# Zeroing work moved from ScalarE to VectorE, a smaller identity matrix, and the last bias matmul placed earlier, in a recommendation tower on one core

### What is the reference?

```python
e = jnp.stack([tbl_f[ids[:, f]] for f in range(50)], axis=1)      # 512 x 50 x 16
gram = jnp.einsum('bid,bjd->bij', e, e)
z = gram[:, I_IDX, J_IDX]                                         # the 1225 pairs i < j
h = jnp.concatenate([z, dense_ctx], axis=1)                       # + 16 dense features
h = jnp.maximum(h @ W_top1 + b_top1, 0.0)                         # 1241 -> 512
h = jnp.maximum(h @ W_top2 + b_top2, 0.0)                         # 512 -> 256
y = h @ W_top3                                                    # 256 -> 1
```

### Which lines change?

Four things change. The identity that the broadcasts use is cut from 128 to 36 columns and lies within the constants, so its own load is gone. The zeros of `fixed` are written by VectorE (one part ahead of the quotients, the other behind the masks) instead of ScalarE, and the first half of the second buffer of `blocks` is zeroed by VectorE in four pieces between its picks and folds of the first tile, while ScalarE zeroes the other half. VectorE writes `adder`, which sums the parts of the second layer's bias, behind the masks instead of at its start; TensorE waits for it ahead of the first bias instead of ahead of everything. The last tile's bias matmul stands ahead of both parts of `product_x(3)` instead of between them.

```diff
@@ -92,7 +92,7 @@
     return f if f < NS else W + f - NS
 
 
-def build_tower(nc, quotients, ids, ids_t, extra, small, big, w1, w2, b2, w3, consts_in, ident_in, out, *tables):
+def build_tower(nc, quotients, ids, ids_t, extra, small, big, w1, w2, b2, w3, consts_in, out, *tables):
     f32 = mybir.dt.float32
     bf16 = mybir.dt.bfloat16
     i32 = mybir.dt.int32
@@ -113,8 +113,7 @@
 
         ids_sb = sb("ids_sb", [P, TILES * F], i32)
         ids_t_sb = sb("ids_t_sb", [W + PARTS, B], i32)
-        consts = sb("consts", [P, 5 + R + BR])
-        ident = sb("ident", [P, P])
+        consts = sb("consts", [P, 5 + R + BR + W + PARTS])
         table = sb("table", [P, START[NS]])
         table_big = sb("table_big", [P, PARTS, BR * D])
         w1_sb = sb("w1_sb", [P, CH, H1])
@@ -122,7 +121,7 @@
         b2_sb = sb("b2_sb", [3 * W, H2])
         b2_parts = sb("b2_parts", [3 * W, H2], bf16)
         w3_sb = sb("w3_sb", [P, H2])
-        ident_bf = sb("ident_bf", [P, P], bf16)
+        ident_bf = sb("ident_bf", [P, W + PARTS], bf16)
         quot_f = sb("quot_f", [W + PARTS, B])
         quot_t = sb("quot_t", [P, B], bf16)
         wide = sb("wide", [P, 2, NQ * P], bf16)
@@ -155,7 +154,6 @@
         ids_loaded = sem("ids_loaded")
         ids_t_loaded = sem("ids_t_loaded")
         consts_loaded = sem("consts_loaded")
-        ident_loaded = sem("ident_loaded")
         tables_loaded = [sem(f"tables_loaded{u}") for u in range(NSC)]
         w1_loaded = sem("w1_loaded")
         w2_loaded = sem("w2_loaded")
@@ -259,7 +257,6 @@
             sp.dma_start(ids_sb[:, 0:NL], ids[:, 0:NL]).then_inc(first_loaded, 16)
             sp.dma_start(ids_t_sb[:], ids_t).then_inc(ids_t_loaded, 16)
             sp.dma_start(consts[:], consts_in).then_inc(consts_loaded, 16)
-            sp.dma_start(ident[:], ident_in).then_inc(ident_loaded, 16)
             sp.dma_start(ids_sb[:, NL:], ids[:, NL:]).then_inc(ids_loaded, 16)
 
             def load_table(u):
@@ -340,12 +337,9 @@
                 return nc.scalar.copy(to, zeros((part.shape[1] * MS * Q // (2 * D), 2)))
 
             act.wait_ge(padded, 1)
-            nc.scalar.copy(fixed[:, :, UPPER:, D:], zeros((2, NS))).then_inc(cleaned, 1)
-            nc.scalar.copy(fixed[:, :, 0:UPPER, 0:D], zeros((2, UPPER))).then_inc(cleaned, 1)
             clear(blocks[:, 0, QP // 2:]).then_inc(zeroed[0], 1)
             act.wait_ge(consts_loaded, 16)
-            act.wait_ge(ident_loaded, 16)
-            nc.scalar.copy(ident_bf[:], ident[:]).then_inc(selector_ready, 1)
+            nc.scalar.copy(ident_bf[:], iota[:, 5 + R + BR:]).then_inc(selector_ready, 1)
 
             def onehots_first():
 
@@ -395,7 +389,7 @@
                 act.wait_ge(mid_cols, t + 1)
                 if t >= 2:
                     act.wait_ge(y_made, 2 * (t - 1))
-                act.wait_ge(zeroed[t % 2], 2 - t % 2)
+                act.wait_ge(zeroed[t % 2], (2, 5)[t % 2])
                 for q in share(t, 0):
                     diagonal(nc.scalar.copy, t, q, YS, MS).then_inc(mid_blocks[0], 1)
 
@@ -470,7 +464,7 @@
             onehots(1, 1)
             place_lower(0)
             shift(0)
-            clear(blocks[:, 1]).then_inc(zeroed[1], 1)
+            clear(blocks[:, 1, QP // 2:]).then_inc(zeroed[1], 1)
             raise_mid(0)
             spread_mid(0)
             onehots(1, 2)
@@ -532,11 +526,9 @@
                 dve.wait_ge(dve_step, steps[0])
 
             nc.vector.memset(moving[:, :, 0, 0:D], 0.0).then_inc(padded, 1)
-            step(nc.vector.memset(adder[:], 0.0))
-            for n in range(3):
-                nc.vector.memset(adder[W * n:W * n + 1], 1.0).then_inc(adder_ready, 1)
             step(nc.vector.memset(quot_t[:], 0.0))
             nc.vector.memset(blocks[:, 0, 0:QP // 2], 0.0).then_inc(zeroed[0], 1)
+            nc.vector.memset(fixed[:, :, UPPER:, D:], 0.0).then_inc(cleaned, 1)
             dve.wait_ge(ids_t_loaded, 16)
             dve.wait_ge(consts_loaded, 16)
             step(nc.vector.tensor_scalar(quot_f[:], ids_t_sb[:], iota[0:W + PARTS, 3 + R + BR:4 + R + BR],
@@ -567,6 +559,15 @@
                                          iota[:, 3 + R:3 + R + BR].unsqueeze(1).to_broadcast([P, TILES, BR]),
                                          ALU.is_equal))
 
+            nc.vector.memset(fixed[:, :, 0:UPPER, 0:D], 0.0).then_inc(cleaned, 1)
+            step(nc.vector.memset(adder[:], 0.0))
+            for n in range(3):
+                nc.vector.memset(adder[W * n:W * n + 1], 1.0).then_inc(adder_ready, 1)
+
+            def clear(n):
+
+                nc.vector.memset(blocks[:, 1, QP // 8 * n:QP // 8 * (n + 1)], 0.0).then_inc(zeroed[1], 1)
+
             def picked_big(m):
 
                 return picked[:, m % 3, 0:BR * D].rearrange("p (d r) -> p d r", r=BR)
@@ -648,7 +649,7 @@
 
             def spread_mid(t):
 
-                dve.wait_ge(zeroed[t % 2], 2 - t % 2)
+                dve.wait_ge(zeroed[t % 2], (2, 5)[t % 2])
                 dve.wait_ge(mid_cols, t + 1)
                 if t >= 2:
                     dve.wait_ge(y_made, 2 * (t - 1))
@@ -717,12 +718,16 @@
 
             pick(0, 0)
             fold(0, 0)
+            clear(0)
             picks(0, 1, 3)
             folds(0, 1, 3)
+            clear(1)
             picks(0, 3, 5)
             folds(0, 3, 5)
+            clear(2)
             picks(0, 5, NSC)
             folds(0, 5, NSC)
+            clear(3)
             pick_big(0)
             fold_big(0)
             pick(1, 0)
@@ -946,6 +951,7 @@
                     pe.wait_ge(w2_loaded, 48)
                     pe.wait_ge(bcast_used, NBC)
                     pe.wait_ge(bias_parts, 3)
+                    pe.wait_ge(adder_ready, 3)
                 else:
                     pe.wait_ge(y_ready, t)
                 nc.tensor.matmul(second_sums(t), adder[:], b2_parts[:], start=True, stop=False)
@@ -971,7 +977,6 @@
             pe.wait_ge(selector_ready, 1)
             pe.wait_ge(quot_ready, 1)
             pe.wait_ge(consts_loaded, 16)
-            pe.wait_ge(adder_ready, 3)
             broadcast(0)
             broadcast(1)
             select(0, 0)
@@ -1031,9 +1036,9 @@
             second_layer(2)
             layer3 = first_layer(3)
             chunks(layer3, 3)
+            second_bias(3)
             product_x(3, 0, CUT)
             chunks(layer3, 5)
-            second_bias(3)
             product_x(3, CUT, YS)
             chunks(layer3, 2)
             second_layer(3)
@@ -1100,8 +1105,7 @@
         "w3": a["W_top3"].reshape(1, H2),
         "consts": np.concatenate([np.arange(P)[:, None], np.tile(np.arange(R), (P, 1)), -np.arange(P)[:, None],
                                   (np.arange(P)[:, None] % W < D), np.tile(np.arange(BR), (P, 1)),
-                                  -(r_of - 1) / 2 - ROWS[BIG] // PARTS * part, 1.0 / r_of], 1).astype(np.float32),
-        "ident": np.eye(P, dtype=np.float32),
+                                  -(r_of - 1) / 2 - ROWS[BIG] // PARTS * part, 1.0 / r_of, np.eye(P)[:, 0:W + PARTS]], 1).astype(np.float32),
     }
     arrays = {f"in_{name}": np.ascontiguousarray(x) for name, x in arrays.items()}
     nc = bacc.Bacc("TRN2", target_bir_lowering=False, num_devices=1)
```

### Where does the old version spend its time?

The page is one execution under the profiler, slowest core; times in us unless marked ns, Lnnn a source line. Parts: engine busy times, 40 slices in busy tenths (PEclk is TensorE's granted clock), DMA queues, the critical chain, the costliest instruction groups (busy, mean ns, idle before and its releaser), DMA issues.

```text
span 130.9 us, 3162 instructions
## 1 busy us (share of the span) xinstructions
PE 115.4 (88%) x1266; PEld 104.3 (80%) x1266; DVE 91.2 (70%) x166; ACT 73.3 (56%) x107; POOL 87.6 (67%) x96
## 2 busy tenths in 40 slices
PE   0199699738999989999989999999989999999992
PEld 0188486627996979999976999998789999899991
DVE  5937857998888779995784599983959663626211
ACT  7765999999699749975433736010933062223110
POOL 2777777877778777787787877777778777780000
PEclk9999999997799999999999999999999999999999
DMA  1899999993451011001110100101001010010000
GB/s 38 237 292 294 387 379 369 373 335 98 131 187 8 10 8 12 5 8 15 7 8 10 8 6 7 12 9 8 7 13 8 5 13 8 5 13 3 5 0 1
DMA packets 9411, 10.92 MB, mean 83 GB/s; under 512 B 2667, under 2 KB 6411, under 8 KB 9395
## 3 DMA queue, kind: packets, MB, share of 16 engines
q1 hardware_dynamic: 6453, 9.96, 23.3%
q0 software_dynamic: 2944, 0.76, 6.8%
HBM read 10.68 MB, written 0.03 MB: 82 GB/s over the span
## 4 chain that ended last, share of the span: by engine, by line
POOL 49%; PE 25%; issue 19%; DVE 4%; DMA 1%; DVEq 0%
POOL moving L325 25%; POOL moving L317 24%; PE p L899 9%; PE gram L892 5%; PE psm L899 4%; PE pt L962 3%; PE gram L899 2%; PE gram L873 2%; DMA ids_sb<-in_ids 1%; DVE blocks L223 1%; DVE fixed L586 1%; DVE picked L597 1%; DVE z L242 1%; DVE h2w L715 0%; PE pt L951 0%
## 5 line engine op out<-in xcount | busy, mean ns | idle before, releaser
L325 POOL DMA_INDIRECT moving<-tbl,ids_sb x48 | 45.4, 945 | 14.6 <-issue 14.6
L317 POOL DMA_INDIRECT moving<-tbl,ids_sb x44 | 42.0, 954 | 15.4 <-issue 13.1
L899 PE MATMUL p<-z,w_sb 128*128 128x128 f32 x312 | 38.7, 275 | 0.0
L847 PE MATMUL psm<-table,onehot 128*128 128x160 f32 (+1 forms) x208 | 33.9, 310 | 4.7 <-DVE picked L597 4.0
L899 PEld LDWEIGHTS p<-z,w_sb 128*128 128x128 f32 x312 | 37.0, 192 | 0.8 <-issue 0.4
L847 PEld LDWEIGHTS psm<-table,onehot 128*128 128x128 f32 x208 | 29.4, 202 | 7.4 <-DVE picked L597 5.3
L586 DVE TENSOR_REDUCE fixed<-picked 128x48 f32<-128x480 f32 (+2 forms) x32 | 19.8, 636 | 0.2
L242 DVE COPY z<-gram 63x384 f32<-63x384 f32 (+1 forms) x18 | 9.3, 515 | 10.9 <-PE gram L892 6.8
L597 DVE TENSOR_TENSOR picked<-psm,mask_more 128x480 f32<-128x480 f32 x20 | 13.1, 654 | 5.2 <-PE psm L847 4.8
L223 ACT COPY blocks<-mcols 32x384 f32<-32x384 f32 (+4 forms) x16 | 13.2, 822 | 4.1 <-DVE mcols L670 3.9
L242 ACT COPY z<-gram 63x384 f32<-63x384 f32 (+1 forms) x18 | 7.8, 434 | 12.9 <-PE gram L892 10.3
(11 more groups left out here) (58 smaller groups left out, 109.3 us busy)
## 6 DMA issues: line engine op xcount, KB each, us to landing
w_sb<-in_w SPq DMA_DIRECT2D x12, 256.0 KB
wide<-quotients SPq DMA_DIRECT2D x9, 320.0 KB, 6.2
moving<-tbl,ids_sb POOLq DMA_INDIRECT x92, 2.4
table<-in_small SPq DMA_DIRECT2D x5, 240.0 KB, 3.8
table_big<-in_big SPq DMA_DIRECT2D x4, 200.0 KB
table<-in_small SPq DMA_DIRECT2D x2, 256.0 KB, 4.8
w_sb<-in_w SPq DMA_DIRECT2D x1, 512.0 KB, 10.1
table<-in_small SPq DMA_DIRECT2D x1, 192.0 KB, 4.8
```

What stands on the lines that cost most here:

```text
L317: nc.gpsimd.indirect_dma_start(moving[:, t, YS + n, 0:D], None, tables[n - 1], bass.IndirectOffsetOnAxis(ap=large_ids[:, t, n:n + 1], axis=0),
L325: nc.gpsimd.indirect_dma_start(moving[:, t, XS + n, 0:D], None, tables[HALF + n - 1], bass.IndirectOffsetOnAxis(ap=large_ids[:, t, HALF + ...
L847: ins = nc.tensor.matmul(psm[:, m % 2, START[f] - START[a]:START[f + 1] - START[a]], onehot[:, t % 2, f, :], table[:, START[f]:START[f + 1 ...
L899: return nc.tensor.matmul(hidden_sums(t, k), w1_sb[:, c, P * k:P * (k + 1)], z[:, t % 2, c, :], start=first, stop=last)
```

### What were the times without the change?

| what | value |
|---|---|
| time, median of 3 runs | 132.71 us (132.67 to 133.25) |
| profiled execution: its own time, and the span of its profile | 132.79 us, 130.9 us |
| PE (TensorE) busy | 115.4 us, 88% of the span |
| DVE (VectorE) busy | 91.2 us, 70% |
| ACT (ScalarE) busy | 73.3 us, 56% |
| POOL (GpSimd) busy | 87.6 us, 67% |
| granted clock of TensorE, mean | 0.987 |
| granted clock from 23 to 33 us, and from 33 to 40 us | 0.89, 0.91 |
| chain that ended last, by engine | POOL 49%, PE 25%, issue 19%, DVE 4% |
| DMA | 10.92 MB; 92 gathers, 2.4 us each from issue to landing |

### Faster or slower?

About level: a run takes 0.16% less time than it did.

The changed kernel took 132.70 us (median; 132.34 to 133.18), the kernel before in the same runs 132.95 us (132.52 to 133.53). The ratio is 0.9984, with a 95% interval of 0.9976 to 0.9992: 0.2 us faster, a difference that is small but clear of noise.

The account below looks back on a forecast made before the run. Gathers issued back to back hold VectorE and so TensorE until 96.02 us; behind that TensorE is busy nearly without a gap. Only the bias move counted: 132.71 - 0.2 = 132.5 us, range 131.8 to 133.1 us.

Parts of the forecast that it names:

- the start moves by 0.6 to 0.7 us: TensorE's first matmul, the broadcast of the quotients: was to start at about 4.7 us instead of 5.35 us.
- the start does not reach the end: VectorE's late columns wait for GpSimd's back-to-back gathers, which nothing moves; almost nothing of the earlier start was to be left.
- TensorE would be 0.65 us ahead at the third tile's product and wait 1.0 us there: At 96.02 us, where VectorE's block copies release TensorE: the wait was to grow from 0.39 us to 1.0 us.
- the last bias matmul, moved into a wait, gives 0.2 us: Bias of 0.27 us at 120.63 us, moved into a 0.31 us wait ahead of 114.10 us: counted as 0.2 us saved.
- the wait ahead of 96.02 us might bring a fall of the clock and 134.2 us: Strongest way to a slower time: longer wait there lowers the granted clock, losing about 1.7 us; slower had chance 0.09.

### Why was the prediction right about the time, and wrong about where 0.2 us come from?

The main cause of the outcome: the earlier start of TensorE is swallowed by its waits for what GpSimd's gathers release, and the change hardly moves the gathers. The last product starts 0.37 us behind VectorE's last block copies before (120.60 and 120.97 us) and 0.35 us after (120.54 and 120.89 us), and the last gather begins 0.10 us earlier. The 0.2 us that are left are best put down to the identity's own load being gone (alone: ratio 0.9968, 0.9953 to 0.9983), and are not due to TensorE's start or to the order of its last bias.

- **That the start moves by 0.6 to 0.7 us: right.** TensorE began at 4.74 us instead of 5.35 us.
- **That the start does not reach the end, because gathers that run back to back from the start hold VectorE, and VectorE holds TensorE: right.** With TensorE's start held back by 1.47 us, the changed kernel still took 0.9972 of the kernel before, and its last product still came 0.36 us behind the last block copies; with three gathers fewer, the kernel before took 0.9800. (With the gathers held back by 2.74 us the changed kernel took 1.0200, but a second stretch at the lower clock is part of that.) The clock says the same. The changed kernel's executions with a mean granted clock of 0.987 had a median of 132.69 us, those with 0.974 one of 132.75 us. The second kind grants TensorE 1.7 us less by an estimate (0.013 of 131 us), and nearly all of that falls into waits. With three gathers fewer, where TensorE had no wait behind 34 us, the executions at 0.974 took at least 1.2 us more than those at 0.987 (131.82 us against 130.60 us).
- **That TensorE would be 0.65 us ahead at the third tile's product and wait 1.0 us there: wrong in its size.** The wait was 0.54 us after 0.39 us. The lead was gone by 33 us (the first tile's first product began at 33.16 us after and 33.13 us before), where the lower clock level lasted 6.8 us instead of 3.4 us in these two profiles. As the stream holds TensorE up afterwards anyway, this changed nothing in the sum.
- **That the last bias matmul, moved into a wait, gives 0.2 us: wrong.** This was the only term of the sum, and it is worth 0: the move alone measured 1.0002 (0.9981 to 1.0022), and without it the changed kernel kept its gain (0.9974, 0.9956 to 0.9992). The step that failed is the reading of what the last product waits for. The bias matmul stood right ahead of it, so it was taken for what the product waited for. But VectorE's last block copies ended 0.37 us ahead of the product, and products behind block copies started as late elsewhere in both traces (114.10 us against 113.75 us, 114.00 us against 113.65 us). The product was waiting for the copies, and they for the last gathers.
- **That the wait ahead of 96.02 us might bring a fall of the clock and 134.2 us: it did not come.** That wait was 0.54 us, and from 96 to 131 us the mean granted clock was 0.99. A longer stretch at the lower level came around 30 us instead, ahead of the waits for the stream, and cost nothing that shows; executions of the changed kernel have a mean granted clock of 0.987 or 0.974, so it is not in every one of them.

So the time was met by luck as far as the 0.2 us go: that one term was worth nothing, and a gain of that size came from a part to which the prediction gave nothing. How the missing load gives it is not shown, and the zeros of `fixed` on VectorE, alone 0.9983 (0.9966 to 1.0000), may have a share in it. With the identity's own load alone gone, the store of the output is not issued earlier (129.14 us, against 129.10 us with the block zeros alone, which gave nothing). From that issue to the end of the span, the profiles of the experiments have 2.5 to 3.0 us in the four kernels that load the identity (3.00, 2.52, 2.58, 2.70) and 1.8 to 2.5 us in four that don't (1.78, 2.52, 2.33, 2.46), means of 2.70 and 2.27 us. That fits the size of the gain, but it is one execution each, from three chips, and the two sets touch; in the pair of profiles of the kernel before and the changed one both have 1.8 us. That the landing of the store is where the time went is a guess that these traces allow, not a finding.

### What carries over to other kernels?

Before a gain is booked for an instruction that stands right ahead of a late one, look at every wait of the late one: compare its start with the end of each engine that feeds it, and with the usual distance between such an end and a start in the same trace (here 0.35 us). Where a stream of gathers runs without a pause from start to end, hold it back and hold the suspected engine back, one at a time, and look in the traces whether the waits in question are still there: here the later stream also brought a second stretch at the lower clock. A small gain that fits a forecast is not yet that forecast's gain: split the change, as here a part that was thought free of effect gave 0.9968 by itself.

### What did the runs show of the hardware?

**VectorE can stretch a gather's issue, and which of two that meet is stretched depends on which began first.** `b_sb<-b_sb,b_parts` is a subtraction with two operands in SBUF. In the kernel before the gather started 0.02 us ahead of it, in the changed one 0.10 us behind it. Before:

```profile
48.01 0.95 POOL L325 DMA_INDIRECT moving<-tbl,ids_sb  x1 [0.30 <-issue]
48.03 0.43 DVE L700 TENSOR_TENSOR b_sb<-b_sb,b_parts 64x256 f32<-64x256 f32 x1
```

After:

```profile
47.77 0.40 DVE L701 TENSOR_TENSOR b_sb<-b_sb,b_parts 64x256 f32<-64x256 f32 x1
47.87 1.13 POOL L322 DMA_INDIRECT moving<-tbl,ids_sb  x1 [0.30 <-issue]
```

The gather took 0.94 to 0.95 us when it was first and 1.13 us when it was second; the subtraction took 0.43 and 0.40 us. With TensorE's start held back the gather came 0.01 us behind the subtraction and took 1.21 us; with the identity's load alone gone it came 0.06 us behind and took 1.15 us. VectorE's block copies of the first tile did the same in the kernel before:

```profile
35.20 1.15 DVE L223 COPY blocks<-mcols 32x416 f32<-32x416 f32 x2
35.32 1.14 POOL L317 DMA_INDIRECT moving<-tbl,ids_sb  x1 [0.30 <-issue]
```

Such a meeting delays every later gather by up to 0.27 us; no run isolates what one costs at the end. The Trainium skill, "SBUF — State Buffer", section "Who interferes with whom", says that VectorE and GpSimd share a pair of ports, and that in VectorE's 2-port modes whichever issues first gets it while the other is fully blocked. The rows agree on the order: the one that began second was lengthened. They do not show a full block: behind a gather of 0.95 us the subtraction took 0.43 us instead of 0.40 us. Of an operation with two inputs in SBUF the same section says that it contends with GpSimd's reads, and infers that it does not hold up the writing of descriptors; here the subtraction lengthened a gather by 0.18 to 0.27 us, and the rows do not tell which of the two was held up.

**The landing of the last store differs by more than the change is worth.** From issue to landing the 2 KB of the output took 1.4 us in the profiles of the kernel before and the changed one, and 1.4 to 2.6 us in those of the experiments, on chips where the kernel before took 0.7 to 0.8 us longer (133.66 to 133.73 us against 132.95 us).

**Around the same wait of 2.4 us for VectorE's picks, TensorE's clock stayed at its lower level for different times:** about 3.4 us in the profile of the kernel before, from 0.9 us behind the wait, and about 6.8 us in that of the changed one, from 1.4 us ahead of the wait's end. The mean granted clock of 0.987 or 0.974 in executions of one and the same kernel suggests that this differs from execution to execution.
